# First group's preparations moved ahead and three slots on, and the last norm's bias on GpSimd

## What was changed

- VectorE builds the diagonals of D and the scaled reverse convolution weights before the first slot, around the weight's quantisation, and not behind the first slot's scans.
- The second group's convolution goes channel half by channel half through the one bank `pre` (half 0, then the transposes of the scaled reverse weights, then half 1, after ScalarE has taken half 0); before, its second half had the bank `c_ps`, and the first C broadcast waited until ScalarE's silu had read it. The silu of that group is at slot 5 (before 4).
- In the first group the z projections, the convolution and silu of the third group are three slots later, its x_dbl and the taking of tokens two; x_dbl, u, softplus and dt x of the second group are one to two slots later and spread over slots 6 to 10 (before 5 to 8).
- At the end VectorE's maximum (L1177) and TensorE's product with the residual (L1708) change places with the last product with C; GpSimd does all its six clips at once and makes the last norm's bias itself; the first piece of the output is split in two.

```diff
...
-TRANSPOSE_REV, COPY_REV = 0, 3
+COPY_REV = 1
 FIRST_STAGES = {"silu": 10, "x_dbl": 13}
...
-FIRST_LATER_STAGES = {"copy x_dbl": 5, "u0": 5, "u1": 5, "take u0": 5, "take u1": 5, "softplus": 7, "dtx": 8}
-SECOND_SILU, SECOND_X_DBL = 4, 4
+FIRST_LATER_STAGES = {"copy x_dbl": 6, "u0": 6, "u1": 7, "take u0": 7, "take u1": 8, "softplus": 9, "dtx": 10}
+SECOND_SILU, SECOND_X_DBL = 5, 5
+LATE = 3
...
-FIRST_EXPS_AFTER = (2, 4, 6, 8, 10, 16, 16, 16, 18, 24, 24, 24, 26, 28, 30, 32)
+FIRST_EXPS_AFTER = (2, 5, 6, 8, 10, 16, 16, 18, 20, 24, 24, 24, 26, 28, 30, 32)
...
-FIRST_TOKENS_SCALED = (((3,), (1,)), ((3,), (2, 3)))
+FIRST_TOKENS_SCALED = (((3,), (1, 2)), ((3,), (3, 4)))
...
-                    if step == n:
+                    if step + late(b, s) == n:
                         prepare(*following(*nxt), stage)
+
+        def late(b, s, by=LATE):
+
+            return 0 if b or s else by
 
...
-        VECTOR_CLIPS, POOL_CLIPS = (0, 1), ((2, 3, 4, 5), (7, 6))
+        VECTOR_CLIPS, POOL_CLIPS = (0, 1), (2, 3, 4, 5, 7, 6)
...
-        LAST_PIECES = ((0, 1), (2, 3), (4, 5), (7,), (6,))
+        LAST_PIECES = ((0,), (1,), (2, 3), (4, 5), (7,), (6,))
...
-            for j in POOL_CLIPS[0]:
+            for j in POOL_CLIPS:
                 clip(nc.gpsimd, j).then_inc(clipped_pool, 1)
             for c in range(len(LAST_PIECES)):
-                if c == 1:
-                    for j in POOL_CLIPS[1]:
-                        clip(nc.gpsimd, j).then_inc(clipped_pool, 1)
+                pool.wait_ge(mv_last_ready, 2 * c + 1)
+                t = piece_tiles(c)
+                nc.gpsimd.tensor_scalar(neg_mean_last[:, t], mv_last[:, t, 0], -1.0, None, ALU.mult).then_inc(neg_mean_ready, 1)
                 pool.wait_ge(mv_last_ready, 2 * (c + 1))
-                t = piece_tiles(c)
                 nc.gpsimd.tensor_tensor(rstd_last[:, t], mv_last[:, t, 1], half[:, t],
                                         ALU.pow).then_inc(rstd_last_ready, 1)
+                pool.wait_ge(neg_mean_ready, c + 1)
+                pool.wait_ge(rstd_last_ready, c + 1)
+                nc.gpsimd.tensor_tensor(bias_last[:, t], rstd_last[:, t], neg_mean_last[:, t], ALU.mult).then_inc(bias_last_ready, 1)
...
             def second_silu():
 
                 nc.scalar.preload_act_table_set(SILU)
-                act.wait_ge(conv_ps, 2)
-                nc.scalar.activation(xs[:, 1, 1, :], c_ps[:, 0, :], ACT.Silu, bias=conv_b[:, FWD, 1:2]).then_inc(conv_sb, 2)
-                act.wait_ge(conv_ps, 3)
-                nc.scalar.activation(xs[:, 1, 0, :], pre[:], ACT.Silu, bias=conv_b[:, FWD, 0:1]).then_inc(xs_ready, 1)
+                prepare(0, 1, "silu")
                 nc.scalar.preload_act_table_set(EXP)
...
                         if first and s == 0 and n == COPY_REV:
+                            prepare(0, 1, "take conv0")
                             for half in range(2):
...
-                            if n == PROJECTIONS_READ[f"z{j}"] and s == j // 2:
+                            if n == PROJECTIONS_READ[f"z{j}"] + late(b, s) and s == j // 2:
...
-                        if n == CONVOLVE_READ and not (last and s >= NG - 2):
+                        if n == CONVOLVE_READ + late(b, s) and not (last and s >= NG - 2):
                             prepare(*following(*following(b, s)), "take conv0")
                         prepares(prepare, b, s, n, last)
-                        if n == FIRST_STAGES["silu"]:
+                        if n == FIRST_STAGES["silu"] + late(b, s):
...
-            def constants():
+            def diagonals():
 
                 dve.wait_ge(dt_cols_in, 16 * 6)
                 for g in range(2):
                     for a in range(DT):
                         nc.vector.tensor_scalar(diag_d[:, g, a, :], ident[:], d_col[:, g, a:a + 1], None, ALU.mult).then_inc(diag_ready, 1)
+
+            def scale_reverse():
+
                 dve.wait_ge(cols_in, 16 * 4)
...
                         if first and s == 0 and n == 0:
                             copy_later_weights()
-                            constants()
...
-                        if n == CLOSING["largest"] and s == 3:
+                        if n == CLOSING["largest"] and s == 3 and not last:
                             largest(b, 0)
...
+            diagonals()
             quantise_weight()
+            scale_reverse()
             own_states()
             first_dtx_halves()
             copy_first_slot()
...
+            largest(BATCH - 1, 0)
             gate_half(BATCH - 1, 1)
...
-            def last_bias(c):
-
-                t = piece_tiles(c)
-                dve.wait_ge(rstd_last_ready, c + 1)
-                nc.vector.scalar_tensor_tensor(bias_last[:, t], mv_last[:, t, 0], -1.0, rstd_last[:, t],
-                                               ALU.mult, ALU.mult).then_inc(bias_last_ready, 1)
-
             for c in range(len(LAST_PIECES)):
                 last_statistics(c)
-                if c:
-                    last_bias(c - 1)
-            last_bias(len(LAST_PIECES) - 1)
             dve.wait_ge(bias_last_ready, len(LAST_PIECES))
...
-                if a and q < 2:
+                if a and q == 0:
                     bank = c_ps[:, 0, :]
                 if q == 1:
-                    pe.wait_ge(ht_sb, CHUNKS)
-                    pe.wait_ge(rep_dtx_sb, 1 if a else 2)
+                    pe.wait_ge(*((conv_sb, 2) if a else (rep_dtx_sb, 2)))
                     if a == 0:
+                        pe.wait_ge(ht_sb, CHUNKS)
                         pe.wait_ge(w_conv_sb, 2)
...
                 if c_banks(b, s, n):
                     pe.wait_ge(ch_vector, vector_c(b, s, n))
                 else:
-                    pe.wait_ge(conv_sb, 3)
+                    pe.wait_ge(ht_sb, CHUNKS)
                 nc.tensor.matmul(c_ps[:, 0, :], select[:, quad_of(s, n), :], x_dbl[:, s % 2, :],
                                  start=True, stop=True).then_inc(c_ps_ready, 1)
...
-                            if n == CONVOLVE[k] and not (last and s >= NG - 2):
+                            if n == CONVOLVE[k] + late(b, s) and not (last and s >= NG - 2):
                                 convolve(*following(*following(b, s)), k // 2, before_conv[s], range(k % 2 * 2, k % 2 * 2 + 2))
...
-                        if first and s == 0 and n == TRANSPOSE_REV:
-                            pe.wait_ge(weights_sb, 6)
-                            for half in range(2):
-                                transpose_scaled_rev(half)
                         for j in range(DT * CHUNKS):
-                            if n == PROJECTIONS[f"z{j}"] and s == j // 2:
+                            if n == PROJECTIONS[f"z{j}"] + late(b, s) and s == j // 2:
...
-                        if n == FIRST_STAGES["x_dbl"] and not (last and s >= NG - 2):
+                        if n == FIRST_STAGES["x_dbl"] + late(b, s, 2) and not (last and s >= NG - 2):
                             make_x_dbl(*following(*following(b, s)), before_x_dbl[s])
...
                             add_units(b, s, n - 3)
-                        if n == TOKENS_TAKEN[0] and not (last and s == NG - 1):
+                        if first and s == 0 and n == SECOND_X_DBL:
+                            make_x_dbl(0, 1)
+                        if last and s == NG - 1 and n == CLOSING["affine"]:
+                            start_last_output()
+                        if n == TOKENS_TAKEN[0] + late(b, s, 2) and not (last and s == NG - 1):
                             take_tokens(*following(b, s), 0)
                         if n == TOKENS_TAKEN[1] and NG * b + s:
                             take_tokens(b, s, 1)
+
+            def start_last_output():
+
+                pe.wait_ge(h_res_ready, 16 * BATCH)
+                pe.wait_ge(xn_sb, 2 * BATCH - 1)
+                nc.tensor.matmul(pre[:], ident[:], h_res[:, 0:TT, :].rearrange("p t m -> p (t m)"), start=True, stop=False)
 
...
             transpose_weights()
+            convolve(0, 1, 0, None)
+            pe.wait_ge(weights_sb, 6)
+            for half in range(2):
+                transpose_scaled_rev(half)
             convolve(0, 1, 1, None)
-            convolve(0, 1, 0, None)
...
```

More of the change, by code:

```diff
@@ L280, in build @@
         bias_last = ch[:, 1, 1, 0:TILES]
+        neg_mean_last = ch[:, 1, 1, TILES:2 * TILES]
         w_q_scaled = ch[:, 2, 0, 0:P]
@@ L302, in build @@
          w_sum, w_sum_all, wq_ready, wq_scaled, bias_last_ready, clipped, out_ps, mv_last_ready,
-         rstd_last_ready, final_ready, stored, g_half, last_spread, last_rstd, x1_sum, final_dve,
+         rstd_last_ready, final_ready, neg_mean_ready, stored, g_half, last_spread, last_rstd, x1_sum, final_dve,
          dtx_t_ps, dbx_ps, xn_stored, xn_in) = [sem(n) for n in (
@@ L312, in build @@
              "w_sum w_sum_all wq_ready wq_scaled bias_last_ready clipped out_ps mv_last_ready "
-             "rstd_last_ready final_ready stored g_half last_spread last_rstd x1_sum final_dve "
```

(10 more changed lines are left out.)

## The computation

```python
def mamba_dir(h, ...):
    x, z = split(h @ W_in.T)
    x = silu(causal_conv4(x) + conv_b)
    dt, B, C = split(x @ Wx.T)
    dt = softplus(dt @ Wdt.T + bdt)
    h_t = exp(dt * -exp(A_log)) * h_(t-1) + dt * x * B     # scan over 1024 tokens
    y = sum_n(h_t * C) + x * D
    return (y * silu(z)) @ W_out.T
x = layernorm(x + mamba_dir(x, fwd) + flip(mamba_dir(flip(x), rev)))
xn = layernorm(x, eps=1e-3) * ln_gamma + ln_beta
gamma, beta = max|xn|, mean|weight|
w_q = clip(round(weight / (beta + 1e-5)), -1, 1)
xq = clip(xn * 128 / gamma, -128 + 1e-5, 128 - 1e-5)
return layernorm(x + (xq @ w_q) * gamma * beta / 128)
```

## Baseline

| | |
|---|---|
| median of 3 runs | 877.41 us (875.42 to 883.15) |
| the profiled execution: time, span | 877.24 us, 875.4 us |
| VectorE busy | 809.3 us (92%) |
| GpSimd busy | 793.4 us (91%) |
| ScalarE busy | 655.1 us (75%) |
| TensorE busy (matmul) | 647.0 us (74%) |

### Profiler output for the unedited kernel

One profiled execution on the slowest core, in us unless ns is written; L12 is line 12 of the kernel. 1 busy time (PEld: TensorE's weight loads), 2 busy tenths in 40 slices (PEclk: granted clock), 3 DMA queues, 4 the chain that ended last, 5 costly groups with the idle time before them and its releaser, 6 DMA issues. The chain is left out here.

```text
span 875.4 us, 9801 instructions
## 1 busy us (share of the span) xinstructions
PE 647.0 (74%) x2651; PEld 263.2 (30%) x2651; DVE 809.3 (92%) x826; ACT 655.1 (75%) x1150; POOL 793.4 (91%) x391
## 2 busy tenths in 40 slices
PE   8668696878779587877769686877769686657574
PEld 4323131323324132323324132323324132123223
DVE  4967999999999999999999999999999999999966
ACT  3568687977888787977888786987888786965614
POOL 0656999999999999999999999999999999999925
PEclk9869697989889796989989897989989898877778
DMA  3928556485675566485585556486575656486003
GB/s 68 199 53 161 124 112 129 91 174 104 129 184 109 114 116 136 91 169 122 121 183 102 131 109 141 92 162 130 121 161 92 139 101 140 100 161 199 25 1 97
DMA packets 81783, 107.07 MB, mean 122 GB/s; under 512 B 43584, under 2 KB 56896, under 8 KB 81472
## 3 DMA queue, kind: packets, MB, share of 16 engines
q1 hardware_dynamic: 80128, 105.91, 56.9%
q10 hardware_dynamic: 1600, 0.53, 0.2%
HBM read 33.80 MB, written 6.55 MB: 46 GB/s over the span
## 5 line engine op out<-in xcount | busy, mean ns | idle before, releaser
L603 POOL TENSOR_TENSOR ring<-step_rep,bc_rep 128x1024 f32<-128x1024 f32 x190 | 447.7, 2379 | 5.0 <-ACT carry L821 4.6
L889 ACT ACTIVATE da_ps<-step_rep,neg_a 128x512 f32<-128x512 f32 x382 | 255.8, 690 | 98.8 <-DVE ring L1207 95.8
L626 POOL TENSOR_TENSOR ch<-ring,bc_rep 128x1024 f32<-128x1024 f32 x120 | 284.7, 2374 | 12.1 <-DVE ring L1207 9.1
L1519 PE MATMUL y_ps<-ch,stack 128*32 128x512 f32 x1024 | 163.2, 713 | 99.5 <-POOL ch L626 64.5
L1207 DVE TENSOR_TENSOR_SCAN ring<-da_ps,carry,ring 128x512 f32<-128x512 f32 x192 | 232.7, 1266 | 4.2 <-ACT da_ps L889 4.1
L1207 DVE TENSOR_TENSOR_SCAN ring<-da_ps,ring 128x512 f32<-128x512 f32 x192 | 220.2, 1203 | 10.3 <-ACT da_ps L889 10.0
L806 ACT ACTIVATE dbx_tok<-c_ps,b_cols 128x256 f32<-128x256 f32 x256 | 111.1, 490 | 31.2 <-PE c_ps L1571 29.0
L1510 PE MATMUL c_ps<-x_dbl,select 128*128 128x512 f32 x160 | 103.2, 732 | 39.0 <-DVE ch L1123 22.8
L1123 DVE TENSOR_TENSOR ch<-ring,c_ps 128x2048 f32<-128x2048 f32 x56 | 126.7, 2263 | 0.0
L1439 PE MATMUL pre<-h_t,w_conv 128*128 128x512 f32 x232 | 106.4, 601 | 3.1 <-ACT xs L749 2.9
L1583 PE MATMUL da_ps<-ident,dbx_tok 128*128 128x128 f32 x512 | 77.1, 286 | 26.0 <-DVE ring L1207 24.9
(11 more groups left out here) (222 smaller groups left out, 639.7 us busy)
## 6 DMA issues: line engine op xcount, KB each, us to landing
step_rep<-step SPq DMA_DIRECT2D x252, 256.0 KB, 5.4
bc_rep<-bc_rows SPq DMA_DIRECT2D x96, 256.0 KB, 5.0
h_res<-in_L_attn_hidden_states SPq DMA_DIRECT2D x4, 512.0 KB, 6.5
x_rows<-xn SPq DMA_DIRECT2D x7, 256.0 KB, 5.6
h_in<-in_L_attn_hidden_states SPq DMA_DIRECT2D x3, 512.0 KB, 7.4
xn_rows<-xhat SPq DMA_DIRECT2D x6, 256.0 KB, 2.0
bc_rep<-x_rows SPq DMA_DIRECT2D x1, 1536.0 KB, 10.0
step_rep<-xn_rows SPq DMA_DIRECT2D x1, 1536.0 KB, 6.6
```

The lines of the kernel that those rows point to most:

```text
L603: nc.gpsimd.tensor_tensor(ring[:, i % RING], dtx_rep[:, r], b_rep[:, s % 2, k, :].unsqueeze(1).to_broadcast([P, 2, CHUNK]), ALU.mult).then ...
L626: nc.gpsimd.tensor_tensor(ch[:, n % CH_RING], ring[:, unit(b, s, n) % RING], c_rep[:, s % 2, k, :].unsqueeze(1).to_broadcast([P, 2, CHUNK] ...
L889: nc.scalar.activation(bank, source, ACT.Exp, scale=neg_a[:, half_of(unit), 2 * (unit % 2) + e, g, k:k + 1]).then_inc(da_ready, 1)
L1519: ins = nc.tensor.matmul(y_ps[column_block(m, e), half_of(m), :], stack[:], ch[:, m % CH_RING, e, :], start=False, stop=place_of(m) == STA ...
```

## Timing with the edit

Run time went down by 0.83%.

The changed kernel takes 870.65 us (median of 16 runs, 864.47 to 875.25) where the kernel before takes 876.02 us (16 runs beside it, 875.29 to 883.15). The ratio is 0.9917 with a 95% interval of 0.9891 to 0.9943: 5.4 us less. The profiled execution took 865.05 us, its span is 863.3 us; it lies at the low end of the changed kernel's runs, which spread over 11 us, and so shows more gain than the usual execution has.

The account below looks back on a forecast made before the run. The prediction took GpSimd and VectorE as both full in later groups (49.00 and 47.98 of 49 us), the first group not so bound. It summed 877.4 - 10 (first group) - 2.5 (closing) = 865 us, range 857 to 873.

Parts of the forecast that it names:

- 10 us from the first group: First group, 67 us long: GpSimd, busy for 47.45 us, was estimated to get back 10 of its 19.6 us.
- Faster by over 1%: Whole kernel: the outcome given chance 0.74, against 0.23 for within 1% and 0.03 for slower by over 1%.
- charged the opening 0 to 2 us: Opening: the twelve moved scalings run while GpSimd is nearly idle, partly in VectorE's waits (one of 2.72 us); cost 0 to 2 us.
- The step that fell short: First group: GpSimd gets back 10 of 19.6 us, net of new waits from the later steps.
- a freed C broadcast: First group: the first C broadcast no longer waits for the second group's silu, removing most of a 6.17 us wait.
- a wait at the silu's table loads: First group: the third group's silu with its table loads falls among the last exps, a new wait; no separate size given.
- whatever the first group wins counts to the end: Later groups: they run at a fixed rate, so the first group's whole gain reaches the kernel's end.
- The late dt x product: Second group's dt x at slot 10: leaves one product ahead of the next group's first, less than its transfers take; no separate size.
- The closing term: Closing: the 2.02 us residual product leaves the path and output activations start about 1 us earlier; 2 to 3 us gained.
- The earlier first bias: Closing: the output's activations, which wait for the first bias, start about 1 us earlier.

## Looking back

### Why the prediction was right in its cause and too large in its size

The forecast was 865 us from 877.4 us, 12 us less: 10 us from the first group, where GpSimd was to get back 10 of the 19.6 us it stood idle, and 2.5 us from the closing. The measured median is 870.65 us, 5.4 us (0.8%) less than the 876.02 us beside it. That is inside the range of 857 to 873 us, but the range is 16 us wide, and the time came out nearer to the forecast than the gain did: the kernel before measured 1.4 us less than the 877.4 us that the forecast started from. "Faster by over 1%" got most of the chances, and the change came out within 1%.

**The main cause: twelve small scalings moved out of the first slot.** With VectorE's diagonals and reverse weights made in the opening and nothing else changed, the kernel took 871.92 us against 875.85 us (ratio 0.9958, interval 0.9944 to 0.9972). With the whole change but for this move it took 875.22 us (0.9994, 0.9973 to 1.0016), no different from before. So the move is what the measured gain hangs on, as predicted. Behind the first slot's scans the twelve took 10.74 us and held up the scans of the second unit; in the opening they take 2.51 us. The prediction charged the opening 0 to 2 us for them. The first scan of the kernel that has this move alone starts at 25.65 us, against 25.57 us before, and in the four traces of the whole change at 24.05 to 25.31 us: no charge shows within the 1.6 us by which the openings differ.

**Why they cost four times less there.** In the old place GpSimd ran its products of 128x1024 elements at the same time, and the twelve took 10.74 / 12 = 0.9 us each in the mean; in the opening GpSimd is nearly idle and each takes 0.21 us. The mean hides two kinds. Four of the twelve took 2.15 to 2.42 us, each until about 0.1 us after the end of the GpSimd product beside it; the other eight ran while GpSimd was idle, at 0.2 us each as in the opening. The Trainium skill, "SBUF — State Buffer", section "SBUF: two separate sides", says that GpSimd and some VectorE instructions share a pair of ports under an exclusive lock, and that "the other fully blocks". The trace agrees by these lengths, 2.15 to 2.42 us beside a product and 0.2 us without one.

**The step that fell short: how much of its idle time GpSimd gets back.** The prediction took it that the gain of the move would reach the end nearly whole, with a freed C broadcast on top, for 10 us in the first group. The move alone shortened that group by 5.4 us of the 10.7 us (from the first scan to the second dt x product of GpSimd, which lies some seven slots into the second group: 94.93 us before, 89.56 us with the move). The next waits in the line nearly kept their size: VectorE's for the C broadcast behind the second group's silu (6.15 us, 6.17 before) and GpSimd's for the softplus ahead of dt x (9.43 us, 10.76 before). The other part of the change, one bank for the second convolution and the later steps three slots on, did remove these two. But it put others in their place: in the fastest of four profiled executions (865.05 us) GpSimd waits 5.83 us for the transfers of the second group's dt x and 3.94 us for TensorE's sums, which free its product buffers. The prediction had the first of these waits and a wait at the silu's table loads, and none for TensorE. From 26 to 121 us GpSimd does not wait for the sums at all in the kernel before, and for 3.9 to 6.5 us in the four executions of the changed one; TensorE is then busy for 7.84 to 8.00 of the 8 us from 48 to 56 us. With the whole change the first group shrank by 7 to 7.7 us in three executions, and by 4.5 us in the fourth, which took 872.68 us. Between 29 and 96 us GpSimd got back 6.25 to 8.07 of its 19.55 us in the four, not 10.

**The later groups do not keep every gain.** The prediction said that whatever the first group wins counts to the end, because the groups behind it run at a fixed rate. Most groups do take the same time to some 0.1 us from trace to trace. But single ones take 0.4 to 2.6 us longer, and from the second dt x to the last scan's end the changed kernel took 716.8, 718.4, 720.3 and 720.9 us where the kernel before took 718.2 us; with the move alone it was 720.4 us, 2.2 us more. Whether the kernel before is as often late there is not shown, since it has one trace.

**The late dt x product was named as a cost, but it is not the one that counts.** The prediction said that dt x at slot 10 leaves too little work ahead of the next group's first product. The trace shows that wait. Yet with softplus and dt x one slot earlier it shrank from 5.83 to 1.33 us and the kernel took 872.53 us against 872.20 us: GpSimd then waited 11.3 us for TensorE's sums between 26 and 121 us, where the executions of the changed kernel have 3.9 to 6.5 us.

**The closing term was right in the traces, and is not shown by the medians.** From the last scan's end to the end the kernel before takes 36.7 us. With the change it takes 34.2 us in all the traces but one, 2.5 us less. Some 2.1 us of that stand ahead of the last output product: the residual product and a maximum have left the way of the last sums. In the 865.05 us execution the closing takes 35.24 us, since the first sixteen matmuls of the quantised product took 3.68 us there, at a granted clock of 0.72 from 840 to 846 us. The earlier first bias itself won little: ScalarE then waits for a later one (1.60 us in that execution, 0.7 us in another) of GpSimd, which now makes six pieces with a power, a negation and a product each. The medians do not show the 2.5 us: the kernel with the moved scalings and the new closing has a ratio of 0.9943 to before, the one with the scalings alone 0.9958, which is 1.3 us apart with overlapping intervals.

**Why the usual execution has less than the trace.** The trace read by itself says 12.1 us. 1.5 us of it stand before the first scan, where TensorE's instructions are the same: there two matmuls of 512 columns and the eight of the convolution behind them took 1.54 and 3.60 us in the 865.05 us execution, 1.91 and 4.86 us in the one of the kernel before, and the rest of the opening followed. Executions of the changed kernel that took longer show TensorE in part at half its clock at spots that GpSimd waits for in the end. The z projections of the first group (the matmuls that make the gate) took 1.91 and 2.07 us instead of 1.02 and 1.13 us, and GpSimd waited 2.07 us more for the softplus behind them; an output product took 3.78 us instead of 2.05 us, at a granted clock of 0.52, and GpSimd waited 3.14 us instead of 0.50 us for the statistics. With TensorE kept busy by twelve unread transposes ahead of each output product, all of these products took 2.05 us and the statistics came in time, but the median was only 1.2 us lower (869.65 against 870.80 us, six runs each). So such moments are shown as one way in which the gain is given back; how much of the some 6 us between the shortest executions (864.5 to 865.3 us) and the median they make up is not settled. Nor is the worth of the one bank and the later steps: without them, and with scalings and closing changed, the kernel took 871.67 us against 868.62 us with them in the same job, with overlapping intervals, while three of four traces put the gain in the first group at 1 us or less and the fourth at a loss of 2.3 us.

### What to carry to other kernels

Small VectorE instructions that belong to the setup are worth moving to where GpSimd is idle, not only off the path: the twelve scalings here shrank from 10.74 to 2.51 us by the move, because four of them had each waited out a GpSimd product. When one blocker goes, count only up to the next wait in the same stage, since 10.7 us moved gave 5.4 us in the group and 3.9 us in the median. And where a kernel's executions spread over 11 us, a single trace of it is one draw: split several traces at the same marks before a difference of a few microseconds is given a cause.

### What the runs showed of the hardware

TensorE's speed at one and the same instruction differs from execution to execution. In the opening, two matmuls of 128x512 took 1.54 us in one execution of the changed kernel and 1.92 us in another, with the same work ahead of them, and the eight behind them 3.60 and 4.12 us; the granted clock reads 1.00 there in both, so the clock is not shown as the reason. In the first group the z projections took 1.91 and 2.07 us where the granted clock was 0.62 (from 64 to 72 us, so in part at the 1.2 GHz level) and 1.02 and 1.13 us where it was 1.00; in the 8 us before, TensorE had been busy for 4.17 us, in the other execution for 4.29 us. The Trainium skill, "TensorE: Matmul & The Clock Gate", section "What's actually happening", says that the number of slow matmuls at a kernel's start varies from run to run; the traces agree for the opening, and show matmuls that are slow in one execution and not in another far behind it, at 64 and at 648 us. The same section of the Trainium skill puts the cost of the start at under 1% of a typical kernel's span; the 1.5 us here are 0.2%, but the whole change gained no more than 0.8%.

A VectorE scaling of 128x128 elements that started beside a GpSimd product of 128x1024 (2.34 to 2.36 us) took 2.15 to 2.42 us, and 0.27 us where GpSimd was idle. Of a row of such scalings one gets through at the end of each GpSimd product, or several where GpSimd pauses: two passed in a pause of 0.39 us, six in one of 1.43 us.

GpSimd's power on 128x4 elements took 1.03 us, on 128x8 elements 1.67 us, and the negation and the product beside it 0.23 and 0.20 us: six small pieces cost GpSimd more than five.
